# Layer 0 attention of a four-layer network as one stage, four heads at a time in 32-row groups

## The edit

Load, projections, attention and output projection of layer 0 become one stage. Four heads are worked on together: their queries and keys stand in four groups of 32 rows (high part, low part and once more one of them, 8 rows each, and a row for the maximum), made on chip by matmuls with a constant `spread`. The work is cut into 16 units (batch, group of four heads, half of the queries) of 8 steps (key tiles). A maximum use is two matmuls of 32 rows into two banks and one reduction of 1024 elements; the maxima are added to the queries by a matmul with the identity. Scores are four matmuls of 32 rows a step and four exponentials of 512 columns, with three banks in a ring between TensorE and ScalarE. Outputs of a unit are turned, divided by their sums and written into the accumulator, and one projection for all heads follows at the end. Cut to its core:

```diff
-        load_stage(nc, per, t["L0_attn_x"], t["ident"])
...
-    with ExitStack() as ctx:
-        heads = SmallHeads(nc, Held(nc, ctx, "L0"))
-        small_qkv_stage(nc, per, "L0_qkv", heads, t["L0_attn_W_qkv"], None, t["L0_attn_b_qkv"],
-                        (t["rotation"], t["cos"], t["sin"]))
-        attention_stage(nc, per, "L0_attn", "small", H8, D8, D8 ** -0.5,
-                        t["L0_attn_W_out"].rearrange("(h d) o -> d h o", d=D8), heads=heads)
-    norm_stage(nc, per, "L0_norm0", per.acc, per.x_rows, bias=t["L0_attn_b_out"])
+    UNITS = 16
+    LEAD = 4
+    LAG = 2
+    KEPT = 4
+    SCALE = D8 ** -0.5
+    STEPS = [(0, 0), (0, 1), (1, 0), (1, 1), (0, 2), (0, 3), (1, 2), (1, 3)]
...
+    def parts_of(u):
+        return u // 8, (u // 2) % 4, u % 2
+    def e_order():
+        yield from (("stack", 0, i) for i in range(4))
+        yield "final", 0
+        for u in range(UNITS):
+            for s in range(8):
+                yield from (("exp", u, s, h) for h in range(4))
+                yield from after_step(u, s)
+        yield "cols", 3
+    def after_step(u, s):
+        if u % 2 == 0 and 1 <= s <= 4 and u // 2 + 1 < UNITS // 2:
+            yield "stack", u // 2 + 1, s - 1
+        if s == 6 and u + 1 < UNITS:
+            yield "final", u + 1
+        if s == 5 and u in (9, 11, 15):
+            yield "cols", {9: 0, 11: 1, 15: 2}[u]
+    def maxima_at(u, s):
+        first = 16 * (u + 1) + 2 * s + LEAD
+        return [divmod(n, 16) for n in (first, first + 1) if n < 16 * UNITS]
+    def m_order():
+        yield from (("max", *divmod(n, 16)) for n in range(16 + LEAD))
+        for u in range(UNITS):
+            for s in range(8):
+                yield from (("max", *n) for n in maxima_at(u, s))
+                if s == 3 and u:
+                    yield "turn", u - 1
+                if s == 6 and u in (9, 11, 15):
+                    yield "rows", {9: 0, 11: 1, 15: 2}[u]
+        yield "turn", UNITS - 1
+        yield "rows", 3
...
+    RING = 3
+    with Stage(nc, "L0_attn") as st:
+        parts = {n: st.sb(n, [P, TOKENS], F32R) for n in ("kh", "kl", "qh", "ql")}
+        flat = st.sb("flat", [P, 2, HALF])
+        t_cos = st.sb("t_cos", [P, 2, HALF])
+        t_sin = st.sb("t_sin", [P, 2, HALF])
+        roped = st.sb("roped", [P, 2, HALF])
+        values = st.sb("values", [P, TILES, H8, 32])
+        keys = st.sb("keys", [P, 2, SEQ], F32R)
+        queries = st.sb("queries", [P, 2, SEQ], F32R)
+        shifted = st.sb("shifted", [P, 2, HALF], F32R)
+        probs = st.sb("probs", [P, KEPT * 4, HALF])
+        part_max = st.sb("part_max", [P, 2, 4, 4, 2])
+        neg_max = st.sb("neg_max", [P, 2, 4, P], F32R)
+        out_cols = st.sb("out_cols", [P, 2, HALF])
+        recip = st.sb("recip", [P, 2, 16])
+        o_cols = st.sb("o_cols", [P, 2, HALF])
+        ps = st.ps("ps", [P, 8, HALF])
...
+        def e_bank(n):
+            return ps[:, 4 + n % RING, :]
+        def m_banks(n):
+            return ps[:, 2 * (n % 2):2 * (n % 2) + 2, :]
+        outs = ps[:, 7, :]
...
+            def stack(Q, i):
+                b, g = divmod(Q, 4)
+                n = e_at["stack", Q, i]
+                rows, cols = slice(32 * g, 32 * g + 32), slice(b * SEQ + (i % 2) * HALF, b * SEQ + (i % 2 + 1) * HALF)
+                x = "kq"[i // 2]
+                pe.wait_ge(low_ready, STEPS.index((i // 2, 2 * b + i % 2)) + 1)
+                at_least(pe, e_drained, n - RING + 1)
+                hi, lo = (2, 3) if x == "k" else (0, 1)
+                nc.tensor.matmul(e_bank(n), spread[rows, hi, :], parts[x + "h"][rows, cols], start=True, stop=False)
+                nc.tensor.matmul(e_bank(n), spread[rows, lo, :], parts[x + "l"][rows, cols],
+                                 start=False, stop=True).then_inc(e_filled, 1)
+            def final(u):
+                b, g, half = parts_of(u)
+                n = e_at["final", u]
+                rows = slice(32 * g, 32 * g + 32)
+                cols = slice(b * SEQ + half * HALF, b * SEQ + (half + 1) * HALF)
+                at_least(pe, e_drained, n - RING + 1)
+                nc.tensor.matmul(e_bank(n), spread[rows, 0, :], parts["qh"][rows, cols], start=True, stop=False)
+                nc.tensor.matmul(e_bank(n), spread[rows, 1, :], parts["ql"][rows, cols], start=False, stop=False)
+                pe.wait_ge(max_joined, u + 1)
+                for j in range(4):
+                    last = nc.tensor.matmul(ps[:, 4 + n % RING, j * P:(j + 1) * P], neg_max[:, u % 2, j, :], ident_r[:, :],
+                                            start=False, stop=j == 3)
+                last.then_inc(e_filled, 1)
+            def maximum(u, j):
+                b, g, half = parts_of(u)
+                q, hp, part = j // 4, (j // 2) % 2, j % 2
+                n = m_at["max", u, j]
+                if j == 0 and half == 0:
+                    pe.wait_ge(e_drained, e_at["stack", u // 2, 3] + 1)
+                at_least(pe, m_drained, n - 1)
+                for k in range(2):
+                    rows = slice(32 * (2 * hp + k), 32 * (2 * hp + k) + 32)
+                    last = nc.tensor.matmul(m_banks(n)[:, k, :],
+                                            queries[rows, (u // 2) % 2, half * HALF + q * P:half * HALF + (q + 1) * P],
+                                            keys[rows, (u // 2) % 2, part * HALF:(part + 1) * HALF],
+                                            start=True, stop=True)
+                last.then_inc(m_filled, 1)
+            def scores(u, s, h):
+                n = e_at["exp", u, s, h]
+                if s == 0 and h == 0:
+                    pe.wait_ge(e_drained, e_at["final", u] + 1)
+                at_least(pe, e_drained, n - RING + 1)
+                rows = slice(32 * h, 32 * h + 32)
+                nc.tensor.matmul(e_bank(n), keys[rows, (u // 2) % 2, s * P:(s + 1) * P], shifted[rows, u % 2, :],
+                                 start=True, stop=True).then_inc(e_filled, 1)
+            def products(u, s):
+                b, g, half = parts_of(u)
+                if s == 0:
+                    at_least(pe, out_saved, u)
+                pe.wait_ge(e_drained, e_at["exp", u, s, 3] + 1)
+                for h in range(4):
+                    last = nc.tensor.matmul(outs[32 * h:32 * h + 32, :], values[:, b * QB + s, 4 * g + h, :],
+                                            probs[:, (s % KEPT) * 4 + h, :], start=s == 0, stop=s == 7,
+                                            skip_group_check=True)
+                last.then_inc(values_done, 1)
+            def turn(u):
+                n = m_at["turn", u]
+                pe.wait_ge(out_saved, u + 1)
+                at_least(pe, m_drained, n - 1)
+                for j in range(4):
+                    last = nc.tensor.transpose(m_banks(n)[:, 0, j * P:(j + 1) * P], out_cols[:, u % 2, j * P:(j + 1) * P],
+                                               per.ident[:, :])
+                last.then_inc(m_filled, 1)
+            def to_cols(c):
+                n = e_at["cols", c]
+                pe.wait_ge(m_drained, m_at["turn", 6 + 8 * (c // 2) + c % 2] + 1)
+                at_least(pe, e_drained, n - RING + 1)
+                for j in range(4):
+                    last = nc.tensor.transpose(ps[:, 4 + n % RING, j * P:(j + 1) * P], per.acc[:, 4 * c + j, :],
+                                               per.ident[:, :])
+                last.then_inc(e_filled, 1)
+            def to_rows(c):
+                n = m_at["rows", c]
+                pe.wait_ge(e_drained, e_at["cols", c] + 1)
+                at_least(pe, m_drained, n - 1)
+                for j in range(4):
+                    out = m_banks(n)[:, 0, j * C:(j + 1) * C]
+                    nc.tensor.matmul(out, per.ones_row[:, :], bo_row[:, :], start=True, stop=False)
+                    last = nc.tensor.matmul(out, o_cols[:, c % 2, j * P:(j + 1) * P], w_out[:, :], start=False, stop=True)
+                last.then_inc(m_filled, 1)
...
+            for n in range(16 + LEAD):
+                maximum(*divmod(n, 16))
+                if n == 15:
+                    pass
+            final(0)
+            for u in range(UNITS):
+                for s in range(8):
+                    ahead = maxima_at(u, s)
+                    scores(u, s, 0)
+                    scores(u, s, 1)
+                    if ahead:
+                        maximum(*ahead[0])
+                    scores(u, s, 2)
+                    scores(u, s, 3)
+                    if ahead:
+                        maximum(*ahead[1])
+                    if s >= LAG:
+                        products(u, s - LAG)
+                    elif u:
+                        products(u - 1, s + 8 - LAG)
+                    for use in after_step(u, s):
+                        if use[0] == "stack":
+                            stack(*use[1:])
+                        elif use[0] == "final":
+                            final(u + 1)
```

(76 more changed lines are left out.)

175 lines of the change are left out of this document (added).

## The program it belongs to

```python
B, T, C = x.shape                      # 2, 1024, 128
H, Dh = (NUM_HEADS, HEAD_DIM)          # 16, 8
qkv = (x @ W_qkv + b_qkv).reshape(B, T, 3, H, Dh).transpose(2, 0, 3, 1, 4)
q, k, v = (qkv[0], qkv[1], qkv[2])
...
q = q * cos + rotate_half(q) * sin
k = k * cos + rotate_half(k) * sin
scale = 1.0 / np.sqrt(Dh)
attn = jax.nn.softmax(jnp.einsum('bhqd,bhkd->bhqk', q, k) * scale, axis=-1)
out = jnp.einsum('bhqk,bhkd->bhqd', attn, v)
out = out.transpose(0, 2, 1, 3).reshape(B, T, C)
return out @ W_out + b_out
```

## Baseline

| what | value |
|---|---|
| median of 3 runs | 3589.4 us |
| span of the profiled execution | 3587.1 us |
| TensorE busy over the span | 3118.0 us (87%) |
| VectorE busy | 1824.6 us (51%) |
| ScalarE busy | 1239.1 us (35%) |
| 0 to 70 us (load and projections): TensorE busy, clock, DMA share | 44.80 us, 0.73, 0.51 |
| 70 to 100 us (attention sets up): TensorE busy, clock | 14.01 us, 0.50 |
| attention jobs run until | about 960 us |

### Its profile

How to read it: one execution, slowest core, us unless ns; L and a number is a source line. 1 busy time by engine, 2 the same in 40 slices (tenths; PEclk the granted TensorE clock), 3 DMA queues, 4 the chain that set the end, 5 groups by cost and what they waited for, 6 DMA issues and landing times. The chain is left out here.

```text
span 3587.1 us, 48335 instructions
## 1 busy us (share of the span) xinstructions
PE 3118.0 (87%) x14997; PEld 1764.4 (49%) x14997; DVE 1824.6 (51%) x4001; ACT 1239.1 (35%) x1974; POOL 1104.5 (31%) x686
## 2 busy tenths in 40 slices
PE   5999999999758997462899994969999999999797
PEld 3344444444336665361455553855555555555444
DVE  4455555555426654323565645555666666666311
ACT  1233333333206664120333431314444444444331
POOL 2000000000014443223466661015555555555400
PEclk6576666666657768695899996979999999999898
DMA  4000000000031001271000000000000000000100
GB/s 133 18 24 18 19 22 18 18 24 18 7 105 40 27 24 40 64 216 46 4 1 2 2 1 15 23 13 3 2 2 1 2 1 2 1 2 1 34 0 12
DMA packets 83610, 90.11 MB, mean 25 GB/s; under 512 B 21069, under 2 KB 64407, under 8 KB 83527
## 3 DMA queue, kind: packets, MB, share of 16 engines
q1 hardware_dynamic: 67478, 66.83, 6.3%
q0 software_dynamic: 4528, 10.70, 1.1%
q10 hardware_dynamic: 11520, 11.54, 1.0%
HBM read 63.22 MB, written 25.17 MB: 25 GB/s over the span
## 5 line engine op out<-in xcount | busy, mean ns | idle before, releaser
L960 DVE TENSOR_REDUCE L_attn_part_max<-L_attn_work 128x1 f32<-128x512 f32 x1280 | 874.0, 691 | 490.9 <-PE L_attn_work L721 486.2
L906 ACT ACTIVATE L_attn_probs<-L_attn_scores 128x1024 f32<-128x1024 f32 x640 | 655.2, 1024 | 1217.5 <-PE L_attn_scores L741 621.0
L680 POOL TENSOR_TENSOR L_attn_prob_sum<-L_attn_prob_sum,L_attn_probs 128x1024 f32<-128x1024 f32 x288 | 683.7, 2374 | 267.2 <-ACT L_attn_probs L906 263.1
L738 PE MATMUL L_attn_scores<-L_attn_queries,L_attn_keys 128*128 128x512 f32 (+1 forms) x1280 | 657.1, 527 | 8.4 <-DMA L_attn_queries_b<-L_attn_max_rows 5.8
L758 PE MATMUL L_attn_outs<-L_attn_probs,L_attn_values 128*32 128x256 f32 (+1 forms) x3584 | 639.2, 564 | 0.0
L738 PEld LDWEIGHTS L_attn_scores<-L_attn_queries,L_attn_keys 128*128 128x128 f32 (+1 forms) x1280 | 263.9, 213 | 259.6 <-issue 165.9
L721 PE MATMUL L_attn_work<-L_attn_keys,L_attn_queries 128*128 128x512 f32 x768 | 347.1, 455 | 39.4 <-DVE L_attn_queries L954 26.7
L205 POOL MEMSET L_norm_power<- 128x16 f32 x8 | 0.9, 114 | 1187.6 <-POOLq L80 1175.7
L721 PE MATMUL L_attn_work<-L_attn_keys_m,L_attn_queries_m 64*128 64x512 f32 x512 | 339.8, 669 | 16.1 <-DVE L_attn_queries L998 10.2
L741 PE MATMUL L_attn_scores<-L_attn_queries_b,L_attn_keys_b 65*128 65x512 f32 x768 | 306.8, 399 | 0.0
L721 PEld LDWEIGHTS L_attn_work<-L_attn_keys,L_attn_queries 128*128 128x128 f32 x768 | 147.4, 192 | 292.4 <-DVE L_attn_part_max L960 202.0
(11 more groups left out here) (284 smaller groups left out, 3747.7 us busy)
## 6 DMA issues: line engine op xcount, KB each, us to landing
L_attn_keys<-L_stack_k SPq DMA_DIRECT2D x64, 128.0 KB, 2.4
L_attn_queries<-L_stack_q SPq DMA_DIRECT2D x64, 128.0 KB, 2.5
L_experts_up<-L_ffn_routed_gate_w SPq DMA_DIRECT2D x48, 128.0 KB, 2.2
L_experts_up<-L_ffn_routed_up_w SPq DMA_DIRECT2D x48, 128.0 KB, 2.4
L_experts_down<-L_ffn_routed_down_w SPq DMA_DIRECT2D x48, 128.0 KB, 2.5
L_stack_q<-L_qkv_qh SPq DMA_DIRECT2D x16, 256.0 KB, 5.1
L_stack_q<-L_qkv_ql ACTq DMA_DIRECT2D x16, 256.0 KB, 5.1
L_attn_keys_m<-L_stack_k SPq DMA_DIRECT2D x32, 128.0 KB, 2.4
```

Of the source, the lines that this page charges most:

```text
L680: nc.gpsimd.tensor_tensor(prob_sum[b][:, :], probs[:, 0, :] if k == 1 else prob_sum[b][:, :], probs[:, k, :], ALU.add).then_inc(probs_adde ...
L738: last = nc.tensor.matmul(scores[:, bank, cols], keys[b][:, k * P:(k + 1) * P], queries[b][:, cols], start=True, stop=small)
L906: nc.scalar.activation(probs[:, k, :], scores[:, k % 2, :], ACT.Exp, scale=scale).then_inc(exp_done, 1)
L960: nc.vector.tensor_reduce(part_max[:, k // 2, k % 2:k % 2 + 1], work[:, bank, :], AX.X, ALU.max).then_inc(work_drained, 1)
```

## Timing with the edit

New time over old: 0.9292, so faster.

The changed kernel takes 3332.3 us, the median of 4 runs (3311.0 to 3346.9), beside 3587.7 us for the kernel before on the same chip: a ratio of 0.9292, 95% interval 0.9245 to 0.9339, so 255 us or 7.1% faster. The forecast was 3240 us with a range of 3140 to 3360.

A forecast was written before the change was run, and what follows sets the result against it. TensorE was taken to bound layer 0's attention: 128 steps of 4.1 us make 525 us, with 75 us before and 10 behind 610 instead of 961, so the kernel takes 3240 us, 8 times in 10 between 3140 and 3360.

The forecast's parts named there:

- TensorE bounds the stage, and the stage is all that changes: Layer 0's steady attention: TensorE sets the pace, busy 876.7 of 900 us at clock 0.65; VectorE and ScalarE mostly wait.
- Matmuls in neighbouring 32-row groups overlap, and 648 us shrink to 260 to 400: Layer 0 scores and maxima: matmuls overlap and weight loads hide, so their 648 us together shrink to 260 to 400 us.
- The old cost of these matmuls: Layer 0 attention before the change: 340 us of TensorE time for maxima and 308 us for scores, 648 us of both.
- Projections of 106 us removed and 50 us of other work added: TensorE in layer 0: per-head projections fall from 106 us to a few; stacking, final queries, maxima matmuls, turning add about 50.
- A setup of 75 us before the first exponential: Start of layer 0's stage: 75 us pass ahead of ScalarE's first exponential.
- A step of 4.1 us, from 4.2 to 5.2 at the old clock and 3.3 at full clock: Each of 128 attention steps: TensorE needs 4.2 to 5.2 us at the old clock, about 3.3 at full; 4.1 taken.
- Strongest way to slower: no overlap and a lower clock, 3740 us: Layer 0 matmuls run one after another, clock stays lower: step about 8 us, stage 1110, kernel 3740; chance of slower 0.04.
- At full clock the three engines are nearly level and wait for each other: Attention steps at full clock, about 3.3 us: TensorE, ScalarE and VectorE are nearly level and wait for each other.

## Looking back

### Why the prediction was right, and where it was off

**Main cause.** The kernel became 255 us faster because TensorE, which sets the pace of layer 0's attention, needs half the time for its 1024 score and maximum matmuls: 305 us with at least one of them running, where it was 605. Two things do this. The first is the overlap of matmuls in different row groups: with all of them put into one group of 32 rows, so that none overlaps another, the time with them is 468 us and the new kernel was only 123 us faster than the old one; 132 us are the overlap. The second is that neighbours now have one row shape, which lets weight loads run under the matmul before. With the maxima given another row shape than the scores as well (64 rows beside 32), the kernel was only some 63 us faster: at least some 60 us come from this. The last 63 us were not taken apart. They should hold more of the same, since with 64 beside 32 rows the shape changed 354 times from a score to a maximum or back, and 619 times in the old kernel; and they are net of what the lower clock took. The removed projections are no large part: the old kernel's other work on TensorE was 118 us and the new one's is 105.

**What took gain back.** The granted clock fell from 0.65 to 0.54. With the score and maximum matmuls of the new stage on all 128 rows, one after another, the clock was 1.00 and the kernel took 3171.4 us, 407 us faster than before: 152 us more than the change gives, though nothing overlaps. That kernel adds four heads into one score, so it shows what the clock is worth and is no finished alternative.

Point by point:

- *TensorE bounds the stage, and the stage is all that changes*: right. 244.0 of 248.6 us are in it, and TensorE is busy 94% of its steady part.
- *Matmuls in neighbouring 32-row groups overlap, and 648 us shrink to 260 to 400*: right in kind and in size: 305 us. Up to four start within 0.01 us. At the lower clock the overlap brings a step from 5.95 to 4.98 us in the mean. The Trainium skill, in "TensorE: Matmul & The Clock Gate", section "Measured speedup vs the span model", has 3.07 times for four matmuls of 32 rows side by side. No run here comes near that: with overlap the 1024 matmuls take 305 instead of 468 us, 1.5 times as fast. The fourth score of a step waits for one of three banks and starts 1.5 us after the first.
- *The old cost of these matmuls was taken as their work*: this was the blind spot. At the lower clock two fifths of the old period were not work: the weight load stood in the open, 0.28 of 0.72 us, because 64 and 65 rows took turns. The old kernel with one zero row more, so that both have 65, took 3273.9 instead of 3579.5 us. In "TensorEngine Tiling (Array Packing)", section "Key Properties", the Trainium skill says that changing the tiling mode drains TensorE. The traces agree, and give the price: 0.72 us a matmul of 512 columns where 0.43 would do at the lower clock, 0.43 where 0.23 would do at full clock.
- *Projections of 106 us removed and 50 us of other work added*: half wrong. The projections are gone, but the added work (stacking, final queries, maxima, turning and the one projection) takes 105 us and not 50.
- *A setup of 75 us before the first exponential*: it came at 91.45 us, 16 us later than forecast and 7 us earlier than before.
- *A step of 4.1 us, from 4.2 to 5.2 at the old clock and 3.3 at full clock*: this is the term that was mis-sized, and 4.1 already lies under its own range at the old clock. It took 4.8 us, at a clock of 0.54. From the first exponential to the norm the forecast has 535 us and the trace 626. By the starts and ends of TensorE's instructions these 626 are 288 of scores and maxima (4.1 us leaves 1.95 a step for them, 250), 222 of products beside them (forecast 224), 77 of other work beside both (forecast 51), and 39 in which TensorE is idle, mostly waiting for an exponential to free a bank (forecast nothing; 10 us were put for the end). With 16 us of the setup the stage is 107 us longer than forecast (717 instead of 610 us); between the forecast 3240 us and the measured median of 3332.3 lie 92, as the profiled execution was some 8 us above that median and the rest of the network 5 us shorter.
- *Strongest way to slower: no overlap and a lower clock, 3740 us*: half of it came true, the clock did fall. The other half was tried: without overlap the kernel took 3455.0 us, not 3740, since the loads hide.
- *At full clock the three engines are nearly level and wait for each other*: they wait at the lower clock too, and that is what the sum left out. With exponentials and reductions cut to 64 of 512 columns the kernel took 3132.8 us, 445 us faster than before. Some 70 us of the 190 beyond the change are shorter waits and an earlier start; the rest came with the clock, which rose to 0.80.

So the cause was forecast rightly, and the time in its range. Two effects that it didn't have, loads freed by the one shape and the fall of the clock, pull opposite ways; that they partly cancel is luck.

What stays open: by what rule rows and the spacing of matmuls together set the clock; whether the shortened exponentials, the shortened reductions or the constant probabilities won it back in the last run named; and how much each part of the last 63 us is worth.

### What to carry to other kernels

Before making small matmuls overlap, look whether their weight loads stand in the open: idle time ending in "issue" just before each load, with contraction sizes that fall into different shapes (here 64 and 65 rows) in turn. Padding the smaller operand with zero rows may give more than a rewrite: here 306 us against 255. And read the granted clock of the stretch: packing the array into 32-row groups can cost the clock what it gains in overlap, so price a plan at both clock levels, and try full rows one after another, with zeros where a head has no rows, as the rival. Whether zeros keep the clock at 1.00 with 128 rows no run here shows; the old kernel with 65 rows, half of them zeros, stood at 1.00 once its loads hid. When a profile has groups that overlap each other, don't add their busy times: here the sum is 452 us and the time 305.

### What the runs showed of the hardware that had not been expected

- Weight loads of one row group hide under matmuls of the same row group, if the row shape is the same: a period of 0.43 us at the lower clock (32 rows) and 0.23 us at the higher (65 rows), with loads of about 0.3 and 0.19 us.
- One row more or less can break this: 64 and 65 rows in turn cost 0.72 and 0.43 us a matmul, 32 and 65 rows in turn cost 0.72 as well.
- The clock depends on how many rows the matmuls use, not only on how busy TensorE is: with 419.7 and 419.4 of 420 us busy, and the same 3.07 us a step at equal clock, it was 0.56 with 32 rows and 1.00 with 128.
- The same 32-row matmuls ran at 0.54 or at 0.80 in the mean, as the exponentials and reductions behind them took 512 or 64 columns (with constant probabilities in the rest), in stretches of 50 us and more at 0.50 or at 1.00.
